# A third slot for the left copies and offset sizes, and the completing row moved first, in a fused sampling-and-convolution kernel

## The edit

`NT`, the number of slots of `near` (the left copies and what becomes of them) and of `shift` (the offset sizes), goes from 2 to 3. ScalarE's two waits for a free slot look one tile further back. The DMA that moves the first row of the new tile into the last place of `samp_dn` of the tile above is issued first of the six moves, not last.

```diff
-NX, NT, NU, NO = 6, 2, 3, 2
+NX, NT, NU, NO = 6, 3, 3, 2
...
                 hold(sp, "sp", samp_done, n + 1 + CREDIT)
                 hold(sp, "sp", out_mm, n - LAG + 1 + CREDIT)
                 a, z = u % NU, (u - 1) % NU
+                if s != 0:
+                    sp.dma_start(samp_dn[P - C:P, z, G - 1], samp[0:C, a, 0]).then_inc(dn_last[z], 16)
                 sp.dma_start(samp_up[C:P, a], samp[0:P - C, a]).then_inc(moved[a], 16)
                 sp.dma_start(samp_up[0:C, a, 1:G], samp[P - C:P, a, 0:G - 1]).then_inc(moved[a], 16)
...
                 sp.dma_start(samp_dn[P - C:P, a, 0:G - 1], samp[0:C, a, 1:G]).then_inc(moved[a], 16)
-                if s != 0:
-                    sp.dma_start(samp_dn[P - C:P, z, G - 1], samp[0:C, a, 0]).then_inc(dn_last[z], 16)
...
                     wait_edges(act, b, s)
-                act.wait_ge(samp_done, n - 1 + CREDIT)
+                act.wait_ge(samp_done, n - 2 + CREDIT)
                 nc.scalar.activation(near[:, t, :, :, 2:WP], ring[:, u % NX, :, :, 1:WP - 1], ACT.Copy)
...
-                act.wait_ge(samp_done, n - 1 + CREDIT)
+                act.wait_ge(samp_done, n - 2 + CREDIT)
                 for k in range(2):
                     act.wait_ge(off_mm[k], n + 1 + CREDIT)
```

## What the kernel has to compute

```python
# x: (8, 32, 384, 384) float32; w_off: (64, 32, 3, 3), w_dcn: (32, 32, 3, 3)
def layer(x, w_off, b_off, w_dcn, b_dcn):
    b, c, h, w = x.shape
    off = (jax.nn.sigmoid(conv2d(x, w_off, b_off, 1)) - 0.5) * 2.0   # two offsets per channel and pixel
    off = off.reshape(b * c, 2, h, w)
    ix = reflect(column - off[:, 0])          # within one pixel of its own place
    iy = reflect(row - off[:, 1])
    wx, wy = ix - floor(ix), iy - floor(iy)
    sampled = v00*(1-wy)*(1-wx) + v01*(1-wy)*wx + v10*wy*(1-wx) + v11*wy*wx
    return conv2d(sampled.reshape(b, c, h, w), w_dcn, b_dcn, 1)

def reference(x, ...):
    return x + layer(group_norm(x, groups=16), ...)
```

## Where the time went without the edit

| quantity | value |
|---|---|
| time, median of 3 runs | 5581.62 us (5576.2 to 5583.72) |
| the profiled execution: time, span | 5596.5 us, 5594.3 us |
| TensorE busy | 4797.4 us, 86% |
| VectorE busy | 4491.8 us, 80% |
| ScalarE busy | 3551.4 us, 63% |
| GpSimd busy | 1403.4 us, 25% |
| DMA | 1084.88 MB, mean 194 GB/s |
| granted TensorE clock, mean | 0.948 of full speed |

### One profiled run, no edit

The page is one execution under the profiler, slowest core; times in us unless marked ns, Lnnn a source line. Parts: engine busy times, 40 slices in busy tenths (PEclk is TensorE's granted clock), DMA queues, the critical chain, the costliest instruction groups (busy, mean ns, idle before and its releaser), DMA issues.

```text
span 5594.3 us, 94838 instructions
## 1 busy us (share of the span) xinstructions
PE 4797.4 (86%) x27996; PEld 2179.8 (39%) x27996; DVE 4491.8 (80%) x3628; ACT 3551.4 (63%) x4638; POOL 1403.4 (25%) x491
## 2 busy tenths in 40 slices
PE   4888888888888888888888888888888888888887
PEld 2333443334433334333433334433343333433333
DVE  7777787878888788778887778888788778887777
ACT  6666656666576665666556665566656666566664
POOL 2222232222222222222222222222222222222222
PEclk9999999999999999999999999999999999999999
DMA  7888878887788877878778887788877888778886
GB/s 231 197 196 197 191 181 198 203 201 193 176 205 205 197 187 179 206 192 199 192 185 190 197 190 189 183 199 206 196 179 184 192 199 201 178 190 201 204 205 162
DMA packets 678175, 1084.88 MB, mean 194 GB/s; under 512 B 118208, under 2 KB 562592, under 8 KB 677792
## 3 DMA queue, kind: packets, MB, share of 16 engines
q1 hardware_dynamic: 636320, 929.92, 70.5%
q10 hardware_dynamic: 41472, 151.01, 9.3%
HBM read 625.91 MB, written 150.99 MB: 139 GB/s over the span
## 4 chain that ended last, share of the span: by engine, by line
PE 45%; issue 22%; SPq 10%; DVE 9%; DMA 7%; ACT 5%; DVEq 0%; ACTq 0%; POOL 0%
PE p_off L557 27%; PE p_out L557 18%; DMA samp_dn<-samp 7%; DVE near L742 3%; DVE samp L719 3%; ACT p_off L508 2%; ACT shift L503 2%; SPq L243 2%; DVE near L732 2%; SPq L290 1%; SPq L292 1%; SPq L291 1%; SPq L285 1%; SPq L284 1%; SPq L304 1%
## 5 line engine op out<-in xcount | busy, mean ns | idle before, releaser
L557 PE MATMUL p_off<-ring,wt 128*64 128x384 f32 x18432 | 3058.6, 487 | 31.1 <-issue 21.6
L557 PE MATMUL p_out<-samp_up,wt 128*64 128x384 f32 x4608 | 1800.0, 546 | 696.7 <-DMA samp_dn<-samp 468.5
L376 POOL TENSOR_TENSOR near<-ring,near 128x1544 f32<-128x1544 f32 x384 | 1340.0, 3489 | 4106.7 <-DVE near L756 4106.7
L557 PEld LDWEIGHTS p_off<-ring,wt 128*64 128x64 f32 x18432 | 1403.0, 137 | 1611.3 <-issue 1464.2
L732 DVE COPY_PREDICATED near<-p_off,ring 128x2292 f32<-128x2292 uint32 x384 | 1057.4, 2754 | 967.3 <-ACT p_off L508 967.0
L557 PE MATMUL p_out<-samp_dn,wt 128*64 128x384 f32 x4608 | 1803.3, 547 | 0.0
L432 ACT ACTIVATE near<-ring 128x2304 f32<-128x2304 f32 x385 | 820.3, 2131 | 998.6 <-DVE samp L719 997.5
L557 PEld LDWEIGHTS p_out<-samp_up,wt 128*64 128x64 f32 x4608 | 676.4, 153 | 1718.4 <-issue 1586.6
L503 ACT ACTIVATE shift<-p_off,bias 128x768 f32<-128x768 f32 x768 | 688.5, 897 | 888.1 <-PE p_off L557 883.9
L508 ACT ACTIVATE p_off<-p_off,bias 128x768 f32<-128x768 f32 x768 | 672.2, 875 | 24.9
L756 DVE TENSOR_TENSOR near<-shift,near 128x1544 f32<-128x1544 f32 x384 | 675.7, 1760 | 0.1
(11 more groups left out here) (47 smaller groups left out, 496.3 us busy)
## 6 DMA issues: line engine op xcount, KB each, us to landing
ring<-in_x SPq DMA_DIRECT2D x3079, 144.0 KB, 3.8
out<-res SPq DMA_DIRECT2D x1536, 96.0 KB, 3.1
stat_in<-in_x ACTq DMA_DIRECT2D x288, 512.0 KB, 4.9
samp_up<-samp SPq DMA_DIRECT2D x384, 289.5 KB, 3.9
samp_dn<-samp SPq DMA_DIRECT2D x384, 289.5 KB, 4.6
samp_up<-samp SPq DMA_DIRECT2D x760, 48.2 KB, 4.6
samp_dn<-samp SPq DMA_DIRECT2D x760, 48.2 KB, 4.7
ring<-in_x SPq DMA_DIRECT2D x36, 512.0 KB, 4.9
```

Of the source, the lines that this page charges most:

```text
L376: nc.gpsimd.tensor_tensor(pair, base, pair, ALU.add).then_inc(v_xlerp, 1)
L557: mm = nc.tensor.matmul(dst[half * HALF:(half + 1) * HALF, g, 0:W], wt[:, conv_no, dx, :], src[:, g, dx:dx + W], start=(dx == 0), stop=(dx ...
```

## Forecast, written ahead of the run

After the change VectorE 11.4, TensorE 11.65 and the row's loop 12 us per tile lie close together; with mismatches and slower transfers 12.5 instead of 13.95 us, 384 x 1.45 = 557 us less: 5030 us, range 4860 to 5230.

## On the chip

The kernel now needs 13.7% less time.

The changed kernel takes 4820.51 us (median of 4 runs, 4814.81 to 4827.82) against 5582.67 us: a ratio of 0.8633, 95% interval 0.8614 to 0.8652, so 762 us or 13.7% less. The forecast was 5030 us with a range from 4860 to 5230.

A forecast was written before the change was run, and what follows sets the result against it.

The forecast's parts named there:

- two loops: Steady part, before: ScalarE's loop sets the short step, the row's loop the long one; neighbouring tiles cost 12.9 and 15.4 us.
- the row's loop: Sum, six issues, landing, output and offset convolutions, ScalarE, picks: about 29.5 us for two tiles before, some 24 after.
- ScalarE's loop: Wait for the previous tile's sum, copies, tanh, relu, then VectorE's 8.8 us to its next sum: about 13.1 us.
- both parts are needed: Third slot removes ScalarE's wait of 1.32 and 2.61 us; row first takes five issues, 3.2 us, out of the row's loop.
- three convolutions were put at 11.65: TensorE's three convolutions cost about 11.65 us per tile at the full clock.
- VectorE stands close behind TensorE: After the change, per tile: VectorE 11.4 us, TensorE 11.65 us.
- the row's loop after the change: With the row moved first: some 24 us for two tiles, 12 us per tile.
- the allowance on top of it: Small mismatches and slower transfers, at about 215 GB/s instead of 195, bring the tile to 12.5 us.
- the 4.7 us of before: The row's landing time in the kernel before, one term of the row's loop.
- The 8.8 us from the picks on: VectorE's time from its picks to its next sum, counted in ScalarE's loop and the row's loop.
- start and image ends: Time outside the steady tiles, which the prediction said would stay unchanged.
- The feared way to a slower kernel: Earlier ScalarE copies and denser transfers lengthen landings to over 8 us, TensorE pauses every tile: about 5640 us; slower 0.02.

## Looking back

### Why the prediction was right in direction and too cautious in size

The main cause of the gain: TensorE no longer pauses ahead of the output convolution for one moved row, the first row of the next tile. Of 781.6 us that the span lost, 554.5 us are idle time ahead of that convolution (696.7 to 142.2 us), and 229 us are matmuls that no longer run at 1.2 GHz behind a pause (mean granted clock 0.948 before, 0.986 after).

- That two loops set the pace was right. One goes through ScalarE's wait for a free slot, which ends with VectorE's sampling sum (put at 13.1 us per tile), the other through the row, which leaves behind that sum and is needed by TensorE (put at 29.5 us for two tiles). With the row first and two slots most tiles took 12.96 us and the kernel 5165 us: the row's loop was nearly gone and ScalarE's loop stood alone. With three slots the row in first, fourth and last place gave 4821, 4950 and 5169 us.
- That both parts are needed was right. Each alone takes off 7.7 to 7.8%, both together 13.7%, a little less than the product of the two (0.923 x 0.9218 = 0.851, measured 0.863). That fits with TensorE then being full: five tiles of six take 11.63 us, and its three convolutions were put at 11.65.
- That VectorE stands close behind TensorE was right. With a third of the output convolution left out TensorE had 375 us less work, the time fell by 42 us only, to 4778 us, and VectorE was busy 94% of it.
- The step that failed is the row's loop after the change, put at 12 us per tile, and the allowance on top of it that made 12.5. It rested on transfers that would land no sooner than the 4.7 us of before, rather later, because the engines move more. They did move more, 225 GB/s, and the row landed sooner, in 3.2 us (median). Its terms were also summed too long: they give 29.8 us for two tiles before, where the sums at 3060.83, 3073.76 and 3089.53 us show 28.7. The 8.8 us from the picks on run to the end of the sum, whose 0.95 us is counted again, and the landing is taken from the start of the row's issue, which is counted among the six. An estimate from rows of the trace after (1.1 us from the sum's start to the issue, 3.2 landing, 0.2, then 3.9, 3.9, 1.8 and 7.9) is 22 us for two tiles or 11 for each. That is under TensorE's 11.65, so nothing is left of the row's loop in an ordinary tile.
- By (4820.5 - 225) / 384, with 225 us for start and image ends as the forecast leaves them, a tile costs 11.97 us on average; 384 x 0.53 us is 204 of the 210 us between forecast and measurement. What stands above 11.63 fits with the one tile in six of 14.4 us, in which SyncE goes for some 4 us without an issue and the row leaves late: 2.8 us in one of six are 0.46 us per tile. The forecast had no such term, and no run took it out. The low end of the range, 4860, still meant 12.07 us for each.
- Why the landing became shorter was in no part of the forecast, which took only the five issues ahead of the row out of the loop. The row now leaves ahead of the five other moves. With this alone it landed in 1.9 us, and ScalarE's 512 KB load for the statistics left just behind it. The third slot does not shorten that landing, it lengthens it to 3.2 us: ScalarE no longer waits for the sum, so the load mostly leaves some 2.2 us ahead of the row. Rows without a load within 8 us still landed in 1.9 us.
- With the row last the same load counts for more. In the kernel before, the sum releases the six moves and the load together, so that the load leaves 3.0 us ahead of the row. Put ahead of the wait by itself, it took the kernel to 5305 us (5.0% less) and the row landed in 2.4 instead of 4.6 us. With three slots and the row last it leaves 5.4 us ahead, and the kernel took 5169 us; put 1.3 us ahead of the row it took 5887 us.
- The Trainium skill, "DMA: Bandwidth & Descriptors", section "Issuing engines are not separate DMA queues", says that DMAs started by the scalar, sync or gpsimd engine run on the same 16 DMA engines and interleave. The runs agree: a load in ScalarE's queue made a move in SyncE's queue land at 4.6 us instead of 2.4.
- The feared way to a slower kernel, denser transfers that lengthen each landing to over 8 us, did not come from density. The slower kernel came with the load moved to 1.3 us ahead of the row: 5887 us, and landings of up to 7.8 us between 1000 and 1600 us.
- What the third slot gives by ending ScalarE's wait and what by moving the load is open in part. With the load ahead of the moves in both and the row last, two slots took 5305 and three 5169 us, so the slot gives something beyond the load's place. With the row first it took off 344 us (5165 to 4821) though the landing became longer. But the load's place is not quite the same in these pairs, and its worth depends on the rest (285 us with two slots, 718 us with three, between other places), so the 432 us of the slots alone can't be split by subtraction.

### What to carry to other kernels

A wait that is taken away moves everything that stood behind it in that queue, DMA issues too: list what else the same event released, and ask which of those transfers is the one that somebody waits for. Of several moves that one event releases, issue first the one that the next consumer needs, and keep bulk loads that nobody waits for from leaving shortly ahead of it. Where two loops are nearly equal, cost each alone: here each fix alone gave more than half. Sum a loop from one start to the same start again, and test the sum on the steps that the trace shows. Here the floor of the fullest engine, 384 x 11.65 + 225 = 4699 us, was 121 us under the measured time, and the floor with an allowance 210 us over it.

### What the runs showed of the hardware

How long a transfer of 48 KB took to land followed what was started shortly ahead of it more than the mean traffic. As the last of six moves it landed in 7.0 us (medians) with a 512 KB load issued 1 to 2 us ahead, in 4.6 to 4.9 us with the load 2 to 4 us ahead, in 2.65 us with it 5 to 6 us ahead, and in 2.4 us with none near. As the first of the six it landed in 3.3 us with the load 2 to 3 us ahead, and in 1.9 us with the load just behind it or with none near. The engines moved 194 GB/s in the run where its median was 4.6 us and 225 GB/s where it was 3.2. Moving that one load per tile from 5.4 to 1.3 us ahead of the row moved the whole kernel from 5169 to 5887 us.

A longer pause of TensorE costs twice. In the kernel before, 124 output convolutions, each behind a pause of 2 us or more, took more than 5 us for their 24 matmuls; in the one at 3069.82 us the first matmuls took 0.84 to 0.90 us each and the later ones 0.49. The others took 4.1 us at most, those behind shorter pauses too.
